# Output projection of a gated cross-attention block: fp32 matmuls replaced by three products of rounded parts, two small VectorE steps moved to GpSimd

### What does this kernel compute?

```python
x = x + tanh(g_xattn) * attention(layernorm(x), ctx)
x = x + tanh(g_ffn) * ffn(layernorm(x))        # fp8-rounded 512x512 product

def attention(index, memory):
    q, k, v = (einsum('bte,hed->bhtd', a, W) for a, W in ((index, Wq), (memory, Wk), (memory, Wv)))
    scores = where(causal, q @ k.T * 64 ** -0.5, -inf)
    thresh = top_k(scores, 25)[..., -1:]       # 0.1 of the 256 keys
    scores = where(scores >= thresh, scores, -inf)
    out = softmax(scores) @ v                  # heads side by side: (b, t, 1024)
    return out @ W_proj + b_proj               # W_proj (1024, 512), all fp32
```

### What was edited?

The output projection takes three matmuls with fp32r operands (high head with high weight, low head with high weight, high head with low weight) where it had one with fp32 operands. The weight is split in the first batch: ScalarE rounds the high part, VectorE subtracts for the low part, and both parts go to a DRAM tensor. From the second batch on ScalarE's queue loads the two parts of each pair (512 KB) into one of two buffers, once for each unit. ScalarE copies the head's context out of PSUM twice, rounded and raw, and GpSimd subtracts for the low part. The low part of ctx, once a batch, and the row maxima times -SCALE, once a unit, move from VectorE to GpSimd. Staging for the first weight loads has five buffers where it had six. Declarations of semaphores are left out below.

```diff
@@ -135,7 +135,10 @@
         w_hi = {n: sb(f"w{n}_hi", [P, EC, HEADS * HD], F32R) for n in "qkv"}
         w_lo = {n: sb(f"w{n}_lo", [P, EC, HEADS * HD], F32R) for n in "qkv"}
-        w_out = sb("w_out", [P, PAIRS, E])
+
+        w_out = sb("w_out", [P, 2, 2, E], F32R)
+        w_out_raw = sb("w_out_raw", [P, 2, E])
+        w_out_kept = nc.dram_tensor("w_out_kept", [PAIRS, P, 2, E], F32)
         w_ffn = sb("w_ffn", [P, EC, E], BF16)
         x_in = sb("x_in", [P, TT, E])
...
@@ -154,7 +157,8 @@
         prob = sb("prob", [P, 2, P_LEN])
         row_sum, row_inv = sb("row_sum", [P, 2, 4]), sb("row_inv", [P, 2, 4])
         prob_t = sb("prob_t", [P, P_LEN])
-        head_out = sb("head_out", [P, 2, T])
+        head_raw = sb("head_raw", [P, T])
+        head_hi, head_lo = sb("head_hi", [P, 2, T], F32R), sb("head_lo", [P, 2, T], F32R)
         res = sb("res", [P, 2, TT, E])
         normed = sb("normed", [P, TT, E], BF16)
...
@@ -217,7 +226,7 @@
         w_dram = {"q": wq, "k": wk, "v": wv}
         stage = [t.rearrange("p a e -> p (a e)") for t in (
-            res[:, 0], res[:, 1], quot[:], grid[:], w_out[:, 4:6, :], w_out[:, 6:8, :])]
+            res[:, 0], res[:, 1], quot[:], grid[:], v_half[:, 1])]
         STAGES = len(stage)
         def by_chunk(t):
...
@@ -267,10 +281,16 @@
                              w_dram[name][g * GROUP:(g + 1) * GROUP].rearrange("h (p c) d -> p h (c d)", c=EC)
                              ).then_inc(w_loaded[n % STAGES], 16)
-            def load_w_out(half):
-                sp.dma_start(w_out[:, half * 4:half * 4 + 4, :],
-                             w_proj[half * E:(half + 1) * E].rearrange("(c p) n -> p c n", p=P)
-                             ).then_inc(w_out_loaded[half], 16)
+            def load_w_out_raw(pair):
+                if pair >= 2:
+                    sp.wait_ge(w_out_split, pair - 1)
+                sp.dma_start(w_out_raw[:, pair % 2, :], w_proj[pair * P:(pair + 1) * P]
+                             ).then_inc(w_out_raw_loaded[pair % 2], 16)
+
+            def store_w_out(pair):
+                sp.wait_ge(w_out_split, pair + 1)
+                sp.dma_start(w_out_kept[pair], w_out[:, pair % 2].bitcast(F32)
+                             ).then_inc(w_out_stored[pair % 2], 16)
             sp.dma_start(x_in[:], rows(x, 0)).then_inc(x_loaded, 16)
             for n in range(FIRST_CHUNKS):
...
@@ -285,11 +305,11 @@
                 load_chunk(n)
             sp.wait_ge(g_full, 2 * TT)
             sp.dma_start(x_in[:], rows(x, 1)).then_inc(x_loaded, 16)
-            load_w_out(0)
+            load_w_out_raw(0)
+            load_w_out_raw(1)
             for n in range(STAGES, len(W_CHUNKS)):
                 load_chunk(n)
             sp.wait_ge(w_split, len(W_CHUNKS))
-            load_w_out(1)
             sp.dma_start(grid[:].bitcast(BF16).rearrange("p t e -> p (t e)")[:, 0:EC * E]
                          .rearrange("p (c n) -> p c n", c=EC),
                          kern.rearrange("(c p) n -> p c n", p=P)).then_inc(kern_loaded, 16)
...
@@ -298,6 +318,10 @@
                 if has_batch(it, 1):
                     sp.wait_ge(g_full, g_count(it, ("tx", 1)))
                     sp.dma_start(x_in[:], rows(ctx, it + 1)).then_inc(c_loaded, 16)
+                for pair in split_pairs(it):
+                    store_w_out(pair)
+                    if pair + 2 < PAIRS:
+                        load_w_out_raw(pair + 2)
                 if has_batch(it, 2):
                     sp.wait_ge(g_full, g_count(it, ("tc", 1)))
                     sp.dma_start(x_in[:], rows(x, it + 2)).then_inc(x_loaded, 16)
...
@@ -442,14 +466,19 @@
                 u = PAIRS * it + p - lag
                 pair = (p - lag) % PAIRS
                 batch = it if p >= lag else it - 1
-                pe.wait_ge(head_copied, u + 1)
-                if static(u) and u in (0, 4):
-                    pe.wait_ge(w_out_loaded[u // 4], 16)
+                b = (p - lag) % 2
+                pe.wait_ge(head_split, u + 1)
+                if static(u) and u < PAIRS:
+                    pe.wait_ge(w_out_split, u + 1)
+                else:
+                    pe.wait_ge(w_out_loaded[b], 16 * (PAIRS // 2 * it + (p - lag - PAIRS) // 2 + 1))
                 if pair == 0 and (not static(batch) or batch > 0):
                     pe.wait_ge(x2_done, TT * batch)
                 for t in range(TT):
-                    last = nc.tensor.matmul(ps_y[t][:], head_out[:, (p - lag) % 2, t * P:(t + 1) * P],
-                                            w_out[:, pair, :], start=(pair == 0), stop=(pair == PAIRS - 1))
+                    tokens = slice(t * P, (t + 1) * P)
+                    for n, (head, part) in enumerate(((head_hi, 0), (head_lo, 0), (head_hi, 1))):
+                        last = nc.tensor.matmul(ps_y[t][:], head[:, b, tokens], w_out[:, b, part, :],
+                                                start=(pair == 0 and n == 0), stop=(pair == PAIRS - 1 and n == 2))
                 last.then_inc(proj_done, 1)
             def turn_ffn(it):
...
@@ -578,6 +607,7 @@
             def exponentials(it, p, lag):
                 u = PAIRS * it + p - lag
                 b = (p - lag) % 2
+                act.wait_ge(max_done, u + 1)
                 for n, j in enumerate(TILES):
                     if n % 2 == 0:
                         act.wait_ge(kept_done, 2 * u + 1 + n // 2)
...
@@ -598,8 +628,28 @@
                 u = PAIRS * it + p - lag
                 if has_unit(it, p - lag - 2):
                     act.wait_ge(proj_done, u - 1)
+                if has_unit(it, p - lag - 1):
+                    act.wait_ge(head_split, u)
                 act.wait_ge(av_done, u + 1)
-                nc.scalar.copy(head_out[:, (p - lag) % 2, :], ps_x[:, 256:512]).then_inc(head_copied, 1)
+                nc.scalar.copy(head_hi[:, (p - lag) % 2, :], ps_x[:, 256:512]).then_inc(head_high, 1)
+                nc.scalar.copy(head_raw[:], ps_x[:, 256:512]).then_inc(head_copied, 1)
+
+            def next_w_out(it, p, lag):
+
+                u = PAIRS * it + p - lag
+                pair, b = (p - lag) % PAIRS, (p - lag) % 2
+                if has_unit(it, p - lag - 2):
+                    act.wait_ge(proj_done, u - 1)
+                if static(u) and u < PAIRS:
+                    act.wait_ge(w_out_raw_loaded[b], 16 * (u // 2 + 1))
+                    if u >= 2:
+                        act.wait_ge(w_out_stored[b], 16 * (u // 2))
+                    nc.scalar.copy(w_out[:, b, 0, :], w_out_raw[:, b, :]).then_inc(w_out_high, 1)
+                    return
+                if static(u) and u < PAIRS + 2:
+                    for n in range(2):
+                        act.wait_ge(w_out_stored[n], 16 * PAIRS // 2)
+                act.dma_start(w_out[:, b].bitcast(F32), w_out_kept[pair]).then_inc(w_out_loaded[b], 16)
             def high_chunks(chunks):
...
@@ -645,6 +695,8 @@
                     if p in (0, 1):
                         empty(it, ("v", 0, p), copy_to(v_half[:, 0, p, :]))
                     if p in (3, 4):
+                        if static(it) and it == 0:
+                            act.wait_ge(w_split, len(W_CHUNKS))
                         empty(it, ("v", 1, p - 3), copy_to(v_half[:, 1, p - 3, :]))
                 if has_batch(it, 1):
                     if p == 2:
...
@@ -673,6 +725,7 @@
                         high_part(xt_hi, xt, x_high)
                     if has_unit(it, p - 3):
                         copy_head(it, p, 3)
+                        next_w_out(it, p, 3)
                     if p == 6 and has_batch(it, 1):
                         high_part(ct_hi, ct, c_high)
                     if has_unit(it, p):
...
@@ -746,10 +799,6 @@
                                 tile(rest, None, j), top[:, b, j, 8 * r:8 * r + 8],
                                 tile(scores, b, j) if r == 0 else tile(rest, None, j), REMOVED))
                 dve.wait_ge(vec_steps, steps[0])
-                if has_unit(it, p - 2):
-                    dve.wait_ge(exp_done, 4 * (u - 1))
-                step(nc.vector.tensor_scalar(max_bias[:, b, :], top[:, b, :, 0], -SCALE, None, ALU.mult))
-                dve.wait_ge(vec_steps, steps[0])
                 nc.vector.tensor_scalar(thr_bias[:, b, :], top[:, b, :, K_TOP - 1], BIG, None, ALU.mult).then_inc(thr_done, 1)
             def statistics(which, src, done):
...
@@ -799,17 +848,17 @@
                 n = step(nc.vector.tensor_tensor(w_ffn[:, c, :], q, g, ALU.subtract))
                 dve.wait_ge(vec_steps, n)
-            def low_c(batch):
-
-                dve.wait_ge(c_high, batch + 1)
-                nc.vector.tensor_tensor(ct_lo[:], ct[:], ct_hi[:].bitcast(F32), ALU.subtract).then_inc(c_split, 1)
+            def low_w_out(pair):
+                b = pair % 2
+                dve.wait_ge(w_out_high, pair + 1)
+                nc.vector.tensor_tensor(w_out[:, b, 1, :], w_out_raw[:, b, :], w_out[:, b, 0, :].bitcast(F32),
```

(46 more changed lines are left out.)

### What did one profiled run look like?

The page is one execution under the profiler, slowest core; times in us unless marked ns, Lnnn a source line. Parts: engine busy times, 40 slices in busy tenths (PEclk is TensorE's granted clock), DMA queues, the critical chain, the costliest instruction groups (busy, mean ns, idle before and its releaser), DMA issues.

```text
span 2525.6 us, 66542 instructions
## 1 busy us (share of the span) xinstructions
PE 2345.4 (93%) x19456; PEld 1836.7 (73%) x19456; DVE 2336.0 (92%) x11587; ACT 1691.7 (67%) x5294; POOL 1507.2 (60%) x2223
## 2 busy tenths in 40 slices
PE   6979999999999999999999999999999999999995
PEld 5757777777777777777777777777777777777772
DVE  7998999999999999999999999999999999999995
ACT  5656666676676776666766666666767766677663
POOL 4445656666556665656665566666566656566655
PEclk8999999999999999999999999999999999999997
DMA  4100010001010010000010100010100001010000
GB/s 162 46 18 18 27 36 26 28 27 35 28 35 27 18 35 28 35 29 33 19 35 26 36 26 28 26 35 28 35 28 18 35 28 34 28 34 19 26 18 34
DMA packets 44014, 81.33 MB, mean 32 GB/s; under 512 B 2896, under 2 KB 9680, under 8 KB 43600
## 3 DMA queue, kind: packets, MB, share of 16 engines
q1 hardware_dynamic: 43600, 76.43, 8.8%
HBM read 59.64 MB, written 16.78 MB: 30 GB/s over the span
## 4 chain that ended last, share of the span: by engine, by line
PE 56%; DVE 25%; issue 10%; ACT 5%; POOL 4%; DVEq 0%; DMA 0%; ACTq 0%; POOLq 0%; another core or an unknown queue 0%
PE ps_g L330 19%; DVE rest L745 11%; PE ps_y L451 10%; PE ps_g L356 10%; DVE top L740 10%; PE ps_x L435 5%; PE ps_s L391 4%; PE ps_t L412 3%; PE ps_g L364 3%; POOL prob L872 2%; ACT prob L585 2%; PE ps_x L418 1%; DVE bn L758 1%; POOL x_in L883 1%; DVE res L847 1%
## 5 line engine op out<-in xcount | busy, mean ns | idle before, releaser
L872 POOL TENSOR_SCALAR prob<-prob,row_inv 128x256 f32<-128x256 f32 (+3 forms) x1024 | 417.3, 428 | 847.0 <-DVE row_inv L723 847.0
L740 DVE MAX8 top<-rest 128x8 f32<-128x256 f32 (+3 forms) x3072 | 759.5, 309 | 0.0
L745 DVE MATCH_REPLACE8 rest<-top,rest 128x256 f32<-128x256 f32 (+3 forms) x2048 | 609.8, 308 | 0.0
L895 POOL TENSOR_TENSOR prob<-scores,prob 128x320 f32<-128x320 f32 x512 | 475.8, 950 | 111.2 <-ACT prob L575 110.4
L585 ACT ACTIVATE prob<-prob,max_bias 128x256 f32<-128x256 f32 (+3 forms) x1024 | 427.8, 422 | 144.6 <-POOL prob L895 144.5
L451 PE MATMUL ps_y<-w_out,head_out 128*128 128x512 f32 x1024 | 484.4, 596 | 3.9 <-DVE res L826 3.9
L330 PE MATMUL ps_g<-xt_hi,wq_hi 128*128 128x256 f32 x1024 | 359.3, 351 | 76.5 <-issue 40.9
L575 ACT ACTIVATE prob<-scores,thr_bias 128x256 f32<-128x256 f32 (+3 forms) x1024 | 356.1, 426 | 106.4 <-DVE thr_bias L753 106.3
L330 PE MATMUL ps_g<-ct_hi,wk_hi 128*128 128x256 f32 x1024 | 298.2, 291 | 24.2 <-ACT v_half L538 23.9
L740 DVE MAX8 top<-scores 128x8 f32<-128x256 f32 (+3 forms) x1024 | 258.1, 312 | 62.5 <-ACT scores L563 54.1
L745 DVE MATCH_REPLACE8 rest<-top,scores 128x256 f32<-128x256 f32 (+3 forms) x1024 | 304.8, 308 | 0.0
(11 more groups left out here) (99 smaller groups left out, 5170.4 us busy)
## 6 DMA issues: line engine op xcount, KB each, us to landing
x_in<-in_x SPq DMA_DIRECT2D x32, 512.0 KB, 3.4
x_in<-in_ctx SPq DMA_DIRECT2D x32, 512.0 KB, 3.4
res<-in_x SPq DMA_DIRECT2D x32, 512.0 KB, 3.4
out<-res SPq DMA_DIRECT2D x32, 512.0 KB, 3.0
w_out<-in_L_xattn_W_proj SPq DMA_DIRECT2D x2, 1024.0 KB, 6.8
res<-in_L_xattn_Wq SPq DMA_DIRECT2D x2, 512.0 KB, 6.6
res<-in_L_xattn_Wk SPq DMA_DIRECT2D x2, 512.0 KB, 7.7
quot<-in_L_xattn_Wv SPq DMA_DIRECT2D x2, 512.0 KB, 4.7
```

The source lines that it names most:

```text
L740: found[j] = step(nc.vector.max(top[:, b, j, 8 * r:8 * r + 8], tile(scores, b, j) if r == 0 else tile(rest, None, j)))
L745: found[j] = step(nc.vector.match_replace(tile(rest, None, j), top[:, b, j, 8 * r:8 * r + 8], tile(scores, b, j) if r == 0 else tile(rest, ...
L872: return nc.gpsimd.tensor_scalar(out_, in_, a, b, ALU.mult, ALU.mult)
L895: nc.gpsimd.tensor_tensor(at, scores[:, b, lo:hi], at, ALU.subtract).then_inc(kept_done, 1)
```

### How fast was the old version?

| what | value |
|---|---|
| median of 3 runs | 2531.97 us (2529.05 to 2537.97) |
| the profiled execution's own time | 2528.69 us |
| its span | 2525.6 us |
| mean granted TensorE clock | 0.978 of full speed |
| PE busy | 2345.4 us (93%) |
| DVE busy | 2336.0 us (92%) |
| ACT busy | 1691.7 us (67%) |
| POOL busy | 1507.2 us (60%) |
| chain that ended last, by engine | PE 56%, DVE 25%, issue 10%, ACT 5%, POOL 4% |
| DMA | 81.33 MB, q1 busy 8.8% of 16 engines; a 512 KB load of x_in or res lands 3.4 us after issue |

### What did the forecast say?

TensorE and VectorE together were taken to bound the kernel, the smaller saving setting the gain: 2532 less 87 us of projection gives about 2445, less 25 us of TensorE idle, plus some 5 for splits; predicted 2425 us, range 2380 to 2480.

### Did it help?

Faster: a run takes 2.4% less time than it did.

| | before | changed |
|---|---|---|
| median | 2532.68 us | 2471.28 us (2468.82 to 2474.70) |
| ratio | | 0.9764 (95% interval 0.9749 to 0.978) |
| profiled span | 2525.6 us | 2472.2 us |
| PE busy / idle | 2345.4 / 180.2 us | 2267.7 / 204.5 us |
| DVE busy / idle | 2336.0 / 189.6 us | 2223.4 / 248.8 us |

The kernel is 2.4% faster, 61 us; the forecast was 107 us. TensorE is busy 77.7 us less, but stands idle 24 us more.

The account below looks back on a forecast made before the run.

Parts of the forecast that it names:

- TensorE's work falls by 87 us: Output projection: six fp32r matmuls take about 1.37 us against 1.71 us, removing 0.34 us a unit, 87 us over 256 units.
- TensorE then becomes the limit, at 2445 us: Whole kernel: VectorE sheds more than TensorE, so TensorE's smaller saving of 87 us sets the time, 2445 us.
- TensorE's idle time falls by 25 us: TensorE's 180 us of idle time: 25 us go, as VectorE's threshold no longer keeps the others waiting.
- some 5 us had been added for the splitting of the weight: Start of the kernel: the weight splits add some 5 us back to the time.
- Work added to GpSimd and ScalarE is held by their idle time: GpSimd gets near 300 us, held by its 847 us wait for row_inv; ScalarE gets one more PSUM copy a unit.
- The strongest case for the other side: GpSimd's order: exponentials and inverse come some 1 us later; half reaching TensorE each slot adds 128 us, giving about 2553 us.
- VectorE loses up to 189 us: VectorE sheds ct_lo and max_bias with the idle before them, up to 189 us, 0.74 us a unit; gains eight weight splits.
- The 83.9 us booked for the low part of ctx: VectorE's ct_lo subtraction: 83.9 us of work leave VectorE, with 42.2 us of idle before it.
- Loads of 512 KB a unit land in the slot: Weight stream from DRAM: 512 KB a unit should land within the slot, as loads of that size take 3.4 us.

### Why the forecast had the sign and missed 46 us

**The main cause of the outcome is VectorE's relief, and the projection took part of it back.** With the two moves to GpSimd alone (row maxima and low part of ctx) and the old fp32 projection the kernel took 2447.3 us, 85 us under the 2532.5 of before (ratio 0.9662, interval 0.964 to 0.9683). With the new projection and both steps left on VectorE it took 2535.0 us, the time of before (1.0013, 0.9998 to 1.0028). Both together took 2471.3 us: on top of the moves the projection costs 24 us. All of the measured 61 us is the moves' gain less that cost. The forecast's sum had it the other way round, 87 us for the projection and 25 us for VectorE's relief. That the sign came out and the time fell inside its range is in good part luck.

A slot is the stretch of the loop in which TensorE goes on by one of a batch's eight units, p = 0 to 7. In all three kernels other than the one before (moves alone, projection alone, both) GpSimd also works in a new order in the slot p = 6, the penalty subtraction ahead of the low part of x. That order was never run by itself. With that order and the new projection in both, the two moves brought 64 us (2535.0 to 2471.3). If the costs simply add, the order holds the other 21 of the 85 us; that is an estimate, and no run shows it.

- *TensorE's work falls by 87 us (six matmuls 0.22 to 0.23 us apart in place of four fp32 passes of 1.71 us together).* Right: the six started 0.23 us apart, and the busy time fell 77.7 us.
- *TensorE then becomes the limit, at 2445 us, because the smaller of the two savings sets the gain.* This step failed. The kernel has no single limit: each slot of the loop has a last wait of its own. The shorter products with nothing added (on one rounded copy and a weight already in SBUF, moves in place) brought about 8 us: 2439.0 us against 2447.3, with 52 us less busy time and 45 us of it back as idle time. They did save 1.28 us a batch, in the slots p = 0, 3, 4 and 6. But slot 1 grew by 0.24 us, as TensorE now waited 0.7 us for ScalarE's copy of v_half where it had waited for nothing, and the slot at the loop's end grew by 0.87 us, with longer stops at the jump back. In the loop with 14 batches a pass, between 400 and 1200 us, where no jump lies, the changed kernel's slots 0, 3 and 4 shrank by 0.32 us each beside the moves alone, and slot 1 grew by 1.35 us.
- *TensorE's idle time falls by 25 us.* It rose from 180 to 205 us. That is most of the miss: the idle time came out 49 us off and the busy time 9 us, and some 5 us had been added for the splitting of the weight. So the profiled span fell by 53 us for 107, and by the medians the miss is 46 us.
- *Work added to GpSimd and ScalarE is held by their idle time (847 us of GpSimd's wait for row_inv).* Wrong in effect. Leaving out ScalarE's second copy and GpSimd's subtraction brought 2471.3 down to 2435.4 us, 36 us for work that lies on engines idle for over a quarter of the span. Leaving out the subtraction alone brought 2453.8 us, with runs from 2446 to 2463, so how the 36 us divide between the two stays open. Idle time ahead of one instruction of an engine doesn't hold work that is put ahead of another: GpSimd waits for row_inv, but head_lo was put ahead of the penalty subtraction, for which ScalarE's exponentials wait, and behind them the copy of v_half that frees TensorE's bank. In slot 1 TensorE waits 1.39 us for that copy, where it waits 0.7 us without the low part and not at all with the moves alone.
- *The strongest case for the other side (head_lo and the row maxima delay the exponentials, 128 us, 2553 us).* Its mechanism was the right one and its size was not: the low part's copy and subtraction cost 36 us, and the 85 us of the moves outweigh it.
- *VectorE loses up to 189 us.* Its busy time fell by 113 us, but its wait for the scores rose from 54 to 153 us. The 83.9 us booked for the low part of ctx were in good part waiting: the subtraction took 2621 ns beside GpSimd's own subtractions and 1225 ns, 39 us in all, when it stood on VectorE with nothing but a 0.2 us instruction beside it. In one instance of the kernel before it was recorded for 2.58 us, 1.50 of them beside GpSimd's, and ended 1.08 us after that one. The Trainium skill's page "SBUF — State Buffer" (section "SBUF: two separate sides") calls the pair of ports that the two engines share an exclusive lock, held for a whole instruction, that a VectorE instruction with two SBUF inputs also takes against a GpSimd instruction that reads SBUF. The trace agrees: what is left behind the overlap, 1.08 us, is about what the subtraction takes alone, and the GpSimd subtraction in front of it kept its time (2363 ns with the overlap, 2354 ns without).
- *Loads of 512 KB a unit land in the slot.* Right: 3.3 us from issue to landing, and the run that kept the stream but not the low part was no slower (2435 us) than the one without a stream (2439 us).

**Where the moves' 85 us are.** With 14 batches in each pass of the loop where there were 2, the kernel before takes 2494.8 us and the moves alone 2429.1: 66 us remain without most of the jumps, and 20 us belonged to them. Of the 2.10 us a batch that this difference is in the slots, 1.93 are in the slot with p = 1: there VectorE's row_inv came 2.01 us after the slot's begin before the change and 0.24 us ahead of it with the moves. The chain over GpSimd and ScalarE made TensorE wait 0.48 us for the scaled rows and 1.08 us for a free bank before, and for neither after. The lateness arises in the slot with p = 6, where VectorE waited for ct_hi and subtracted the low part of ctx: there its thresholds come 2.3 us later than with the moves, in the slot before it only 0.25 us. So it was VectorE's lateness in one slot of eight, not its busy share, that the moves paid for. The section "Optimization Strategies" of the page "Perfetto Trace Analysis" in the Trainium skill advises to speed up the engines for which an idle TensorE waits. The trace agrees, with one addition: the wait named was ScalarE's (1.08 us, for v_half), and the engine to relieve was VectorE, further up the chain.

**What stays open.** At the jump TensorE stands for 2.9 to 3.5 us before, 1.6 to 3.5 us in the changed kernel and 1.2 to 1.7 us with the moves alone. No other engine's event ends that stop in the trace, and no run shows what sets its length. Slot by slot the changed kernel loses 0.27 us a batch to the moves alone at 14 batches a pass, 9 us in 32 batches, where the medians differ by 19. It is 8 us behind when the scores of the third batch begin (202.5 against 194.5 us). The splitting of the weight at the start isn't the reason: the kernel that splits it too but leaves out the low part of the context (2 batches a pass) begins them at 193.9 us. Whether head_lo would cost less behind the penalty subtraction wasn't tried, nor was GpSimd's new order by itself.

### What carries over to other kernels?

When two engines are each over 90% busy, don't take the smaller saving as the gain: make a table of the loop's slots, find the last wait in each, and count a saving only in the slots where its engine is the last, and only down to the wait that comes next. Before work is put on an engine with idle time, look at which of its instructions it will stand ahead of, and who waits for that one. And run the parts of a combined change one by one: here the small moves, with the order that came with them, carried 85 us, and the large one, which shortens TensorE's work by 0.33 us a unit (84 us in all), cost 24 us.

### What did the runs show of the hardware?

- One VectorE subtraction of 128x1024 fp32 took 2621 ns while GpSimd ran subtractions, and 1225 ns when GpSimd was idle or ran a 0.2 us instruction. GpSimd's penalty subtraction that started beside it took 1.84 us in the instance shown, where the mean of all is 0.95 us before and 0.88 us after the change.
- After TensorE's stop of 3.08 us at the jump the granted clock of the next 4.3 us was 0.65, a mix of 1.2 and 2.4 GHz, and matmuls of 256 columns started 0.21 us apart where they start 0.12 us apart at the full clock. After a stop of 1.23 us they kept 0.12 us. The q and k projections behind the jump took 4.5 us in place of 3.1. The section "What's actually happening" of the Trainium skill's page "TensorE: Matmul & The Clock Gate" names these two levels, the lower one for an idle array and the higher one for a busy array; both spacings agree.
- Taking out 12 jumps back of a two-batch loop brought this kernel 38 us, 3.2 us each, and with VectorE relieved 18 us, 1.5 us each. So the price of a jump isn't fixed.
